# One semaphore ahead of the scan, and the early reset product as bf16, in a recurrent step of a GRU kernel

## The diff under test

`r_made` and `rh_hi` become one semaphore, `scan_in`, that ScalarE and VectorE both raise; the scan and the early product on TensorE wait for its value `2 * step + 2`. The early product `-R_early * H` is written as bf16 into the upper half of the fp32 word that the scan reads; the lower halves stay zero from a memset at the start, so that the scan reads the same rounded value as fp32. `whh_neg` becomes two f16 tiles, the upper part and the rest, and two matmuls (f16 weights, bf16 operand) take the place of the fp32 one.

```diff
-        whh_neg = sb("whh_neg", [128, C])
+        whh_neg = sb("whh_neg", [128, 2, C], F16)
...
+        def early_top(i):
+
+            return state[:, i].rearrange("p b s -> p (b s)").bitcast(BF16).rearrange("p (b u) -> p b u", u=4)[:, :, 3]
...
-        r_made, z_made, keep_made, cand_made, h_made = (sem(n) for n in
-            ("r_made", "z_made", "keep_made", "cand_made", "h_made"))
-        rh_hi = sem("rh_hi")
+        z_made, keep_made, cand_made, h_made = (sem(n) for n in ("z_made", "keep_made", "cand_made", "h_made"))
+        scan_in = sem("scan_in")
...
-            nc.scalar.mul(whh_neg[:], gru_sb[:, WHH, :], -1.0).then_inc(whh_neg_made, 1)
+            nc.scalar.mul(whh_neg[:, 0, :], gru_sb[:, WHH, :], -1.0).then_inc(whh_neg_made, 1)
...
                     if step == 0:
-                        act.wait_ge(slots_set, 1)
-                    nc.scalar.activation(factors[:, p, :, 1], r_in, ACT.Sigmoid).then_inc(r_made, 1)
+                        act.wait_ge(slots_set, 2)
+                    nc.scalar.activation(factors[:, p, :, 1], r_in, ACT.Sigmoid).then_inc(scan_in, 1)
...
             nc.vector.memset(factors[:], 0.0).then_inc(slots_set, 1)
+            nc.vector.memset(state[:], 0.0).then_inc(slots_set, 1)
...
             h0 = vec[:, V_COND:V_COND + B]
+            dve.wait_ge(slots_set, 2)
             nc.vector.tensor_copy(state[:, 0, :, 0], h0).then_inc(h_made, 1)
...
+            nc.vector.tensor_tensor(whh_neg[:, 1, :], gru_hi[:, WHH, :], gru_sb[:, WHH, :],
+                                    ALU.subtract).then_inc(whh_neg_made, 1)
...
-                    nc.vector.scalar_tensor_tensor(out=state[:, old, :, 1], in0=r_early[:, p, :], scalar=-1.0, in1=h_old,
-                                                   op0=ALU.mult, op1=ALU.mult).then_inc(rh_hi, 1)
-
-                    dve.wait_ge(r_made, step + 1)
-                    dve.wait_ge(rh_hi, step + 1)
+                    nc.vector.scalar_tensor_tensor(out=early_top(old), in0=r_early[:, p, :], scalar=-1.0, in1=h_old,
+                                                   op0=ALU.mult, op1=ALU.mult).then_inc(scan_in, 1)
+
+                    dve.wait_ge(scan_in, 2 * step + 2)
                     nc.vector.tensor_tensor_scan(parts[:, p].rearrange("p b s -> p (b s)"),
...
-            pe.wait_ge(whh_neg_made, 1)
+            pe.wait_ge(whh_neg_made, 2)
...
-                    pe.wait_ge(r_made, step + 1)
-                    pe.wait_ge(rh_hi, step + 1)
+                    pe.wait_ge(scan_in, 2 * step + 2)
                     c_out = RH_bank[par][:, N + t * B:N + (t + 1) * B]
                     if step == 0:
                         project_first(2, 0, 128)
-                    mm(c_out, whh_neg[:], state[:, slot(step), :, 1], start=False, stop=False, skip_group_check=True)
+                    for part in (1, 0):
+                        mm(c_out, whh_neg[:, part, :], early_top(slot(step)), start=False, stop=False,
+                           skip_group_check=True)
```

## The computation

```python
def step(H, xs):                      # 128 steps in series, H is 16 x 128
    xz, xr, xh = xs
    Z = sigmoid(xz + H @ Whz.T + bhz)
    R = sigmoid(xr + H @ Whr.T + bhr)
    H_tilda = tanh(xh + R * H @ Whh.T + bhh)
    H_new = Z * H + (1.0 - Z) * H_tilda
    Y = H_new @ Whq.T + bhq
    return (H_new, Y)
x = x + ffn(gelu(low_rank(x)))        # before the GRU, on all tokens
x = x + expert_ffn(gru(x))            # behind it, on all tokens
```

## Baseline

| what | value |
|---|---|
| time before, median of 3 runs | 237.51 us (237.18 to 238.22) |
| the profiled execution, its own time | 236.89 us |
| its span | 235.1 us |
| TensorE (PE) busy | 228.8 us, 97% |
| VectorE (DVE) busy | 193.7 us, 82% |
| ScalarE (ACT) busy | 165.5 us, 70% |
| granted TensorE clock over the span | 1.0 of full speed |
| fp32 product of L1591, two passes a step | 256 matmuls, 257 ns each, 46.4 us busy |
| scan of L945, one a step | 128, 225 ns each, 28.8 us busy |

### Its profile

One profiled execution on the slowest core, in us unless ns is written; L12 is line 12 of the kernel. 1 busy time (PEld: TensorE's weight loads), 2 busy tenths in 40 slices (PEclk: granted clock), 3 DMA queues, 4 the chain that ended last, 5 costly groups with the idle time before them and its releaser, 6 DMA issues.

```text
span 235.1 us, 9859 instructions
## 1 busy us (share of the span) xinstructions
PE 228.8 (97%) x3569; PEld 197.6 (84%) x3569; DVE 193.7 (82%) x1172; ACT 165.5 (70%) x835; POOL 6.7 (3%) x18
## 2 busy tenths in 40 slices
PE   8999999999999999999999999999999999999995
PEld 8988888888888888888888887888888887888895
DVE  3878889999988898888988898888888897878883
ACT  4767887876768776877768775877668776576752
POOL 5310000000000000000000000000000000000000
PEclk9999999999999999999999999999999999999999
DMA  6920000000000000000000000000000000000000
GB/s 205 372 82 7 3 0 4 3 4 1 3 25 1 3 4 4 22 3 4 4 22 4 3 3 3 25 3 4 0 25 6 3 0 3 26 3 1 4 25 22
DMA packets 3369, 5.52 MB, mean 23 GB/s; under 512 B 558, under 2 KB 2138, under 8 KB 3322
## 3 DMA queue, kind: packets, MB, share of 16 engines
q1 hardware_dynamic: 3314, 4.90, 6.1%
q10 hardware_dynamic: 8, 0.01, 0.0%
HBM read 3.85 MB, written 1.05 MB: 21 GB/s over the span
## 4 chain that ended last, share of the span: by engine, by line
PE 91%; DVE 4%; issue 2%; ACT 1%; DVEq 0%
PE RH L1591 14%; PE RH L1198 8%; PE O L1111 8%; PE F L1089 8%; PE Z L1198 7%; PE O L1028 6%; PE F L1095 2%; PE Z L1239 2%; PE RH L1197 2%; PE RH L1235 2%; PE RH L1050 2%; PE Z L1224 2%; PE Z L1213 2%; PE Z L1197 2%; PE O L1004 1%
## 5 line engine op out<-in xcount | busy, mean ns | idle before, releaser
L1591 PEld LDWEIGHTS RH<-state,whh_neg 128*128 128x128 f32 x256 | 38.1, 188 | 18.7 <-ACT factors L485 8.0
L1591 PE MATMUL RH<-state,whh_neg 128*128 128x16 f32 x256 | 46.4, 257 | 1.2
L516 ACT ACTIVATE RH<-RH 128x16 f32<-128x16 f32 x128 | 21.5, 168 | 28.6 <-PE RH L1198 24.6
L945 DVE TENSOR_TENSOR_SCAN parts<-factors,state 128x32 f16<-128x32 f32 x128 | 28.8, 225 | 14.2 <-DVE state L940 1.5
L481 ACT ACTIVATE r_early<-O 128x16 f32<-128x16 f32 x127 | 23.4, 184 | 23.4 <-PE O L1028 19.6
L940 DVE SCALAR_TENSOR_TENSOR state<-r_early,state 128x16 f32<-128x16 f32 x128 | 22.6, 177 | 10.9 <-ACT r_early L481 9.5
L511 ACT ACTIVATE keep<-z_sb 128x16 f32<-128x16 f32 x128 | 28.2, 220 | 2.3
L960 DVE TENSOR_TENSOR m_lo_part<-m 128x16 f16<-128x16 f32 x128 | 22.4, 175 | 4.4
L485 ACT ACTIVATE factors<-RH 128x16 f32<-128x16 f32 x128 | 23.8, 186 | 3.0
L1198 PE MATMUL RH<-parts,gru_hi 128*128 128x16 f16 x128 | 23.3, 182 | 0.5 <-DVE parts L945 0.5
L958 DVE TENSOR_TENSOR m<-keep,RH 128x16 f32<-128x16 f32 x128 | 21.9, 171 | 2.3 <-ACT RH L516 1.3
(11 more groups left out here) (310 smaller groups left out, 958.4 us busy)
## 6 DMA issues: line engine op xcount, KB each, us to landing
w_sb<-w SPq DMA_DIRECT2D x2, 512.0 KB, 5.6
outT<-res SPq DMA_DIRECT2D x7, 128.0 KB, 1.9
xs_sb<-xsT SPq DMA_DIRECT2D x1, 640.0 KB, 7.3
ffn_sb<-ffn SPq DMA_DIRECT2D x2, 256.0 KB, 3.7
first_sb<-first SPq DMA_DIRECT2D x1, 279.0 KB, 3.1
second_sb<-second SPq DMA_DIRECT2D x1, 256.0 KB, 4.7
xs_sb<-xsT SPq DMA_DIRECT2D x1, 256.0 KB, 5.0
gru_sb<-gru SPq DMA_DIRECT2D x1, 256.0 KB, 5.2
```

Of the source, the lines that this page charges most:

```text
L945: nc.vector.tensor_tensor_scan(parts[:, p].rearrange("p b s -> p (b s)"), factors[:, p].rearrange("p b s -> p (b s)"), state[:, old].rearr ...
L1591: mm(c_out, whh_neg[:], state[:, slot(step), :, 1], start=False, stop=False, skip_group_check=True)
```

## Forecast, written ahead of the run

The prediction took each step's loop of latencies, not TensorE, to bound the kernel: 237.5 - 7.7 (second wait) + 0.5 (start-up) = 230.3 us, given as 230.8 for TensorE's other work, range 228.0 to 237.0.

## Timing with the edit

The kernel now needs 3.6% less time.

| | before | after |
|---|---|---|
| time, median | 237.87 us (237.18 to 238.39, 4 runs) | 229.25 us (229.04 to 229.53, 4 runs) |
| ratio after to before | | 0.964, 95% interval 0.961 to 0.967 |
| span of the profiled execution | 235.1 us | 227.2 us |
| TensorE / VectorE busy | 228.8 / 193.7 us | 217.4 / 197.8 us |
| granted TensorE clock | 1.0 | 1.0 |

The kernel is 3.6% faster. The medians lie 8.6 us apart and the spans of the two traced executions 7.9 us: the traced one of the kernel before, at 236.89 us, ran faster than its median.

A forecast was written before the change was run, and what follows sets the result against it.

The forecast's parts named there:

- a second wait ahead of the scan: Between early product and scan: one semaphore starts the scan 0.06 us earlier each step, 7.7 us off over 128 steps.
- the step's loop of latencies: From one `m_lo_part` to the next: 1.64 us a step, 128 steps being 210 of the 237.5 us; TensorE does not release it.
- the sign of it: At the early product: early R ends at 120.37, the product starts at 120.41; one pending wait costs 0.03 to 0.04 us.
- The step that was wrong: On TensorE: the fp32 product, holding it 0.24 us, would bind once the scan is earlier; two 16-bit products end that.
- the start-up: Ahead of the steps: the memset and the extra weight part were allowed 0.5 us more.
- TensorE's other work: On TensorE within the steps: it may hold some of them, so 230.8 us was given in place of 230.3.
- The way to the other side: TensorE, with gaps in each step, loses full granted clock in some chunks; about 242 us; chance of slower 0.08.

## Review

### Why the prediction was right, and where a step of it was wrong

The prediction said 230.8 us, from 0.06 us a step for a second wait ahead of the scan. The measured 229.25 us lies in its range, and its main cause holds: with two semaphores the scan waits twice, the second wait is still pending when the inputs come, and this costs 0.07 us a step. But one of the prediction's steps was wrong, one cost was missed, and the sum came so close partly by luck.

**What sets the time.** The prediction took the step's loop of latencies, not TensorE at 97% busy, for what bounds the kernel. This held. In the changed kernel TensorE's busy time fell by 11.4 us, but that is not where the time comes from: the 16-bit products alone, with two semaphores kept, took 238.55 us, ratio 1.0047 to the kernel before. One semaphore alone, with all fp32 work kept, took 227.39 us, ratio 0.9593.

**The main cause: a second wait that is still pending, on VectorE.** Before, the early product and the full R ended within 0.01 us of each other, and the scan started 0.10 us later. With one semaphore the scan starts 0.03 to 0.04 us behind the early product. With a second wait put back into the changed kernel on VectorE alone, for the same semaphore's value one lower, the kernel took 238.73 us in place of 229.25, and the distance from the early product's start to the scan's grew from 0.23 to 0.30 us. The Trainium skill tells of such instructions in Perfetto Trace Analysis, section "Identifying Dependency Chains": an instruction that waits on several engines may have EventSemaphore instructions put in front of it; the program agrees.

**It is the pending state that costs, not the extra instruction.** With the extra wait on VectorE replaced by one that was satisfied long before, the distance stayed 0.23 us and the kernel took 230.21 us. There the separate instruction holds the satisfied wait and the scan carries the pending one; in the kernels that paid the 0.07 us, the separate instruction held a wait that was pending until the last input came. No kernel was run with the two pending waits in the other order, and why a pending separate wait costs 0.07 us is not shown. The prediction had seen the sign of it in the early product, which has two waits as well, one of them on an H that is long ready, and starts 0.04 us behind the early R. The Trainium skill, in VectorE: DVE Perf Modes, section "Rules for kernel authors", advises for chained operations to reduce their count and not the semaphores. Carried over to this wait for two engines, the rule would make the merge worth nothing; here it is worth 0.07 us a step, and for a pending second wait on the loop the measurement decides against the rule.

**The size of it.** The prediction put the wait at 0.06 us a step, 7.7 us. With one semaphore on both engines and everything else left in fp32, the distance from the early product's start to the scan's falls by 0.07 us in the regular step (0.28 to 0.21 us), and by 9.7 us over 128 steps (36.8 to 27.1 us), five longer waits of the kernel before among them.

**The missed cost: the write as bf16.** The prediction gave the early product the same duration in its new form. It takes 196 ns in place of 177, and it lies on the loop: 128 x 0.019 = 2.4 us. With the two 16-bit matmuls kept and the product written as a full fp32 word, it took 176 ns and the kernel 227.30 us. The changed kernel was not timed beside that one, but the traces agree: from the first scan to the last it is 206.1 us in the changed kernel, 204.0 with the fp32 write and 204.3 with one semaphore and everything in fp32. So on that stretch the change is 9.7 us less for the wait and 2.6 us more for the write, 7.1 us together (36.8 to 29.7 us), close to the 7.7 of the prediction. That closeness is luck: it had the wait too small and the write at nothing, two errors of opposite sign. Whether the conversion or the write of two bytes in each word of four costs the 19 ns was not separated.

**The step that was wrong: that the fp32 product would bind once the scan was earlier.** The prediction held that the two fp32 passes keep TensorE busy for 0.24 us and would then hold up the last small matmul. With one semaphore on both engines and the fp32 product kept, they did not: that matmul started 0.05 us behind the scan's end as before, and 227.39 us beats the whole change. The prediction had overlooked that TensorE waited for the same two semaphores, so that its passes also start earlier, 0.06 us in place of 0.14 behind the early product in the step shown. It had also taken the 0.24 us between the first fp32 pass and the next matmul for what the passes cost, when the scan set that distance; they need 0.21 to 0.22. With everything in fp32, one semaphore, and a second wait on TensorE alone in front of the fp32 passes, the kernel took 231.45 us: there the passes bind by 0.03 us a step (4.0 us more from the scans to `m` over 128 steps). So that step would have been right, though at less than half the price of the scan's wait, had TensorE kept both waits. Of the change, only the merge of the semaphores pays; the bf16 form costs 1.9 us and brings nothing.

**The rest.** The prediction allowed 0.5 us more for the start-up and another 0.5 for TensorE's other work. The second did not show: the time from scan to `m` is 91.3 us over 128 steps in both kernels. As to the first, the first scan came at 12.6 us in place of 13.0. It came at 12.8 and 12.9 in the two variants near 227.3 us, so this is tied to no part of the change that was tested. Single long steps also moved: steps 3, 78, 100 and 111 became 0.22, 0.42, 0.25 and 0.41 us shorter, step 50 became 0.21 us longer. What steps 78 and 111 lost lies mostly on the stretch ahead of the scan and is part of its 7.1 us. In step 78 of the kernel before, with both inputs ready at 143.84 and the fp32 passes already under way at 143.98, the scan came 0.47 us late:

```profile
143.65 0.18 ACT L485 ACTIVATE factors<-RH 128x16 f32<-128x16 f32 x1
143.66 0.18 DVE L940 SCALAR_TENSOR_TENSOR state<-r_early,state 128x16 f32<-128x16 f32 x1
...
143.98 0.37 PE L1591 MATMUL RH<-state,whh_neg 128*128 128x16 f32 x2
...
144.31 0.23 DVE L945 TENSOR_TENSOR_SCAN parts<-factors,state 128x32 f16<-128x32 f32 x1 [0.47 <-DVE state L940]
```

Which steps are long goes with the instructions of the kernel and not with a wait being pending: steps 57, 68, 78, 111 and 123 are long in all three kernels with 16-bit products and an extra wait on VectorE, satisfied or pending, and 15 and 38 in both kernels with one semaphore and fp32 products. What causes them stays open.

**The way to the other side.** The prediction named a fall of the granted clock through gaps on TensorE, and put its price at 4.5 us without a row behind it. The changed kernel kept 1.0 in all four executions. The fall came where a second wait on VectorE was pending: beside the variants, the kernel before had a mean clock of 0.978 to 0.993 in 8 of 25 executions, the 16-bit products with two semaphores in 4 of 10, and the changed kernel with the pending second wait in 4 of 8; in the 20 executions of the five kernels without such a wait it never fell. On one chip the kernel before took 237.67 to 239.49 us with such a clock and 236.37 to 237.14 without. Its median there, 237.0 us, becomes 236.9 over the executions at 1.0 alone, so the clock is little of what the merge gains. In the traced fall the clock was at its lower level (0.50, 1.2 GHz) from 204 to 207 us, after TensorE had been busy for 18.7 of the 20 us up to 200 and for 2.6 of the 3 us behind them, and two steps took 0.3 us longer than the regular one. That the gaps caused the falls was not tested.

### What to carry to other kernels

Where two inputs of a small instruction on a latency loop arrive nearly together from two engines, let both raise one semaphore and wait once for its sum, on every engine that waits for them; here this alone took the kernel from 237.0 us to 227.39. A wait that is satisfied early may stay. Before you replace an instruction that looks slow, look at what the one behind it waits for: if that is another engine's result, as for the last small matmul behind the fp32 passes here, a faster form gains nothing. And a form that lengthens a small operation on the loop, here by 19 ns, costs that much in each of the 128 steps.

### What was not expected of the hardware

- A pending second wait, as an instruction of its own, costs 0.066 us a step on VectorE (8.5 us over 128 steps), and one that is satisfied early nothing on that stretch (29.4 us against 29.7 over 128 steps); in front of TensorE's fp32 passes the pending one moved their start from between 0.05 and 0.10 us to between 0.14 and 0.15 us behind the early product's end in most steps.
- A `scalar_tensor_tensor` over 128x16 took 196 ns with a bf16 output in the upper half of each word and 177 ns with an fp32 output into the same words.
- In the matmul of the early product, 16-bit halves and fp32 made no difference to the loop: 227.30 us with two 16-bit matmuls, 227.39 us with two fp32 passes of 254 ns each.
